# VectorE copies the index column of each expert scatter

**Profiler page.** One profiled execution on the slowest core, in us unless ns is written; L12 is line 12 of the kernel. 1 busy time (PEld: TensorE's weight loads), 2 busy tenths in 40 slices (PEclk: granted clock), 3 DMA queues, 4 the chain that ended last, 5 costly groups with the idle time before them and its releaser, 6 DMA issues. The chain is left out here.

```text
span 1181.7 us, 19755 instructions
## 1 busy us (share of the span) xinstructions
PE 1042.0 (88%) x6297; PEld 642.8 (54%) x6298; DVE 520.6 (44%) x1963; ACT 327.8 (28%) x854; POOL 275.0 (23%) x416
## 2 busy tenths in 40 slices
PE   8967579956968998999989999889999999999997
PEld 7962235533455555555556555565456655555553
DVE  6837887884672222222222222237865643121212
ACT  4624755771121111111111111234254420000000
POOL 1852021110002333333333333410030001121211
PEclk9977889977988999999999999989999999999999
DMA  8857005118515574767677565570030005000000
GB/s 321 241 126 248 1 0 176 65 55 207 205 38 183 156 223 146 230 196 248 177 248 248 174 204 151 178 207 0 1 143 1 2 1 160 1 1 0 14 14 28
DMA packets 74653, 148.28 MB, mean 125 GB/s; under 512 B 12930, under 2 KB 24970, under 8 KB 73758
## 3 DMA queue, kind: packets, MB, share of 16 engines
q1 hardware_dynamic: 63750, 129.11, 33.0%
q0 software_dynamic: 9520, 14.56, 6.1%
q10 hardware_dynamic: 1320, 3.84, 1.3%
HBM read 128.16 MB, written 19.33 MB: 125 GB/s over the span
## 5 line engine op out<-in xcount | busy, mean ns | idle before, releaser
L1412 ACT ACTIVATE att<-ba,b 128x64 f32<-128x64 f32 x180 | 41.7, 314 | 232.9 <-PE ba L1335 232.9
L1318 PE MATMUL ba<-shared,att 128*64 128x256 f32 x736 | 91.2, 391 | 0.0
L2536 PE MATMUL acc<-tiles 128*128 128x400 f32 x256 | 90.6, 505 | 0.0
L2602 DVE SCALAR_TENSOR_TENSOR tiles<-bf,shared 128x400 f32<-128x400 f32 x64 | 32.4, 568 | 129.9 <-PE bf L2521 129.6
L1318 PE MATMUL ba<-Wmem,att 128*64 128x256 f32 x672 | 84.6, 395 | 1.0 <-ACT att L1397 0.5
L1343 PE MATMUL ba<-shared,att 128*64 128x256 f32 x736 | 84.6, 383 | 0.3 <-ACT att L1412 0.3
L1343 PE MATMUL ba<-Wmem,att 128*64 128x256 f32 x704 | 79.7, 379 | 0.0
L1432 DVE TENSOR_TENSOR att<-ba,att 128x256 f32<-128x256 f32 x45 | 19.1, 425 | 135.8 <-PE ba L1343 135.8
L2495 PE MATMUL bf<-shared,Wmem 128*128 128x400 f32 x192 | 70.0, 501 | 2.3 <-PEq L53 1.6
L2536 PEld LDWEIGHTS acc<-tiles 128*128 128x128 f32 x256 | 47.1, 190 | 40.4 <-issue 8.6
L1427 DVE TENSOR_SCALAR att<-ba,b 128x64 f32<-128x64 f32 x180 | 38.7, 277 | 68.6 <-PE ba L1335 68.5
(11 more groups left out here) (412 smaller groups left out, 1881.6 us busy)
## 6 DMA issues: line engine op xcount, KB each, us to landing
Wmem<-in_W SPq DMA_DIRECT2D x16, 2048.0 KB, 9.2
shared<-in_W SPq DMA_DIRECT2D x16, 2048.0 KB, 9.1
cT<-in_ctxT SPq DMA_DIRECT2D x8, 1444.0 KB, 14.7
ctx_rows<-in_ctx SPq DMA_DIRECT2D x8, 1280.0 KB
Wmem<-in_Wkv SPq DMA_DIRECT2D x2, 2048.0 KB, 8.3
tiles<-in_WoT SPq DMA_DIRECT2D x4, 1024.0 KB
Wmem<-in_WiT SPq DMA_DIRECT2D x3, 1024.0 KB, 6.9
cost_mem<-dist SPq DMA_DIRECT2D x8, 330.6 KB, 5.0
```

Of the source, the lines that this page charges most:

```text
L1318: ins = pe.matmul(pa[part][h * Q:(h + 1) * Q, :], xT[:, k, :], w[:, k, h * HH + part * DQ:h * HH + (part + 1) * DQ], start=k == 0, stop=k ...
L1412: act.activation(hT[:, j, :], pt[0][:, n * P + half * Q:n * P + (half + 1) * Q], ACT.Relu, bias=b1[:, bass.ds((e + u) * HJ + j, 1)]).then_ ...
L2536: ins = pe.matmul(acc[k][:, 0:NT4], WoT[:, f, k * P:(k + 1) * P], hs[i % 4][:, :], start=f == 0, stop=f == FJ - 1)
L2602: dve.scalar_tensor_tensor((h1[i % 4], h2[i % 2])[k][:, :], bank[i % NBK][:, 0:NT4], 0.0, wb[k][:, g * NT4:(g + 1) * NT4], ALU.max, ALU.mu ...
```

**Starting point.**

- median of 3 runs: 1178.19 us (1177.99 to 1180.57)
- profiled execution, its own time: 1184.01 us
- its span: 1181.7 us
- PE busy: 1042.0 us, 88% of the span
- DVE busy: 520.6 us, 44%
- POOL busy: 275.0 us, 23%
- expert stage, 378 to 768 us: PE busy: 356.85 of 390.00 us
- the same: granted clock: 0.98 of full speed
- the same: share of the DMA engines, GB/s: 0.64, 176

**Computes.**

```python
def _L0_ffn_ref(x, gate, W1, b1, W2, b2):
    raw_gate = jax.nn.softmax(jnp.einsum('btd,de->bte', x, gate), axis=-1)
    _, topk_idx = jax.lax.top_k(raw_gate, TOP_K)          # 3 of 16
    mask = jax.nn.one_hot(topk_idx, raw_gate.shape[-1], dtype=raw_gate.dtype).sum(axis=2)
    gate_topk = mask * raw_gate
    gate_topk = gate_topk / jnp.maximum(jnp.sum(jnp.abs(gate_topk), axis=-1, keepdims=True), EPS)
    hidden = jax.nn.relu(jnp.einsum('btd,edh->bteh', x, W1) + b1)       # 512 -> 1024
    expert_out = jnp.einsum('bteh,ehd->bted', hidden, W2) + b2          # 1024 -> 512
    return jnp.einsum('bte,bted->btd', gate_topk, expert_out)

x = x + _L0_xattn_ref(ctx_1024, _layernorm(x, axis=-1))
x = x + _L0_ffn_ref(_layernorm(x, axis=-1), ...)
x = x + _L1_xattn_ref(ctx_1024, _layernorm(x, axis=-1), mask_BxS2_bk0, ...)
x = x + _L1_ffn_ref(_layernorm(x, axis=-1), ...)
```

**Modification.** VectorE copies the index column of the scatter, after the wait for the scatter that used the same buffer before and ahead of the product with the gate. GpSimd's copy and its wait for it are gone; its wait for `y_ok` now covers both.

```diff
-        def output(c, u, y, y_out, before):
+        def output(c, u, y, to_row, y_out, before):
             dve.wait_ge(y_mm, c)
             dve.tensor_tensor(raw, py, b2[u], ALU.add).then_inc(py_rd, 1)
+            dve.wait_ge(y_out, before)
+            dve.sem_inc(took, 1)
+            dve.tensor_copy(to_row[:, :], res["oidx"][:, bass.ds(c - 1, 1)])
             dve.wait_ge(py_rd, c + 1)
-            dve.wait_ge(y_out, before)
             dve.tensor_scalar(y, raw, res["gate_s"][:, bass.ds(c - 1, 1)], None, ALU.mult).then_inc(y_ok, 1)
...
-                    output(m + e + u, u, y_more, more_out, 16 * m)
+                    output(m + e + u, u, y_more, to_more, more_out, 16 * m)
...
-                output(m1 + e + u + 1, u, y_last, last_out, 16 * e + 16 * u + 16)
+                output(m1 + e + u + 1, u, y_last, to_last, last_out, 16 * e + 16 * u + 16)
...
         def scatter(c, y, to_row, y_out):
             pool.wait_ge(y_ok, c)
-            pool.tensor_copy(to_row[:, :], res["oidx"][:, bass.ds(c - 1, 1)]).then_inc(to_ok, 1)
-            pool.wait_ge(to_ok, c)
             pool.sem_inc(took, 1)
             pool.indirect_dma_start(out=half_rows(res["sum_d"]), out_offset=bass.IndirectOffsetOnAxis(ap=to_row[:, 0:1], axis=0),
                                     in_=y, in_offset=None, compute_op=ALU.add).then_inc(y_out, 16)
```

More of the change, by code:

```diff
@@ L1255, in expert_parts @@
     last_out, more_out, zeros = sem("last_out"), sem("more_out"), sem("zeros_e")
-    from_ok, to_ok = sem("from_ok"), sem("to_ok")
+    from_ok = sem("from_ok")
     took = sem("took_e")
```

**Effect.** Run time went down by 1.3%.

| | before | after |
|---|---|---|
| median | 1178.09 us (4 runs) | 1163.53 us (1158.77 to 1167.03, 4 runs) |
| ratio of the two | | 0.9873, 95% interval 0.9833 to 0.9913 |
| profiled execution, its own time | 1184.01 us | 1163.98 us |
| its span | 1181.7 us | 1161.6 us |
| expert stage, first to last output | 387.70 us | 371.14 us |

The change makes the kernel faster by 14.6 us, 1.3%; 26 us were forecast. Between the profiled executions lie 20 us. Of these 3.5 us lie ahead of the first output of the stage (378.52 against 375.00 us from the start), where the two programs do the same. Behind the last output nothing differs (415.5 us in both). The other 16.6 us lie in the stage.

The account below looks back on a forecast made before the run. The prediction took the expert stage to be held up by gathers that GpSimd issues late; 23 us from waits plus about 3 us from the clock made 26 of 1178.2 us, so 1152 us, range 1143 to 1166.

Parts of the forecast that it names:

- The largest term of the sum: Expert stage: 1.0 us taken from each of TensorE's 23 waits for a gather, 23 us of the 26 us forecast.
- Who bounds the stage: Expert stage: TensorE is stopped by the gather of the next rows, issued late by GpSimd; 29.9 us idle in 23 waits.
- How much leaves GpSimd's path: Ahead of each scatter: copy (0.18 us) and idle wait (0.8 us) both go, about 1.0 us in each of 45 chunks.
- VectorE's copy, priced at 0.1 us of delay for each output: Expert stage: VectorE's copy can run while it waits for its own addition; priced at 0.1 us.
- A gather behind two scatters in a row: Example chunk: two scatters in a row each late by 1.0 us, so this gather moves about 2 us; others 1 us.
- The sum of 23 us from 23 waits: TensorE's waits for gathers: 23 waits of 1.3 us on average, 1.0 us taken from each, 23 us.
- The clock, 3 us from fewer long stalls: TensorE's matmuls behind long stalls: sixteen took 3.07 us at a lowered clock; fewer such stalls give back about 3 us.
- The rival that was named: Expert stage: weight loads set the gather's landing, stalls stay, VectorE's copy costs 4.5 us, time 1183 us; slower: 0.02.

**Why the prediction was right in its direction and too large.**

The measured time, 1163.5 us, lies in the predicted range of 1143 to 1166 us, near its upper end and 11.5 us above the figure that was forecast. The largest term of the sum was over twice too large, so it is partly luck that the range still held the result.

The main cause of the 14.6 us: GpSimd's scatters go out 0.36 us sooner after the output, and so the gathers behind them go out earlier too. TensorE's idle time in the expert stage fell from 31.4 to 21.2 us. Most of that, 7.9 us, lies in the 14 stalls at gathers that are issued beside a 2 MB load of W1. On average these gathers went out 0.43 us behind the load's issue before and go out 0.21 us ahead of it after, and their rows reach TensorE 7.31 and 6.75 us after it. The rest of the gain is that TensorE's clock fell less often, which the runs size only loosely. With VectorE's copy kept and GpSimd's put back, waited for, the kernel took 1177.7 us, as before. With all but 64 KB of each W1 load left out the change gained 0.8 us in the expert stage in place of 16.6 (and the whole kernel took 1150.4 us with the change and 1146.6 us without it, most of that difference ahead of the stage).

- **Who bounds the stage: right.** The prediction put the loss on gathers that GpSimd issues late. TensorE waited 29.9 us for them in 23 waits before, and 19.8 us in 22 waits after. The busy time that TensorE needs for the stage's matmuls at full clock is about 346 us (measured in both kernels with small loads), against a stage of 387.7 us before.

- **How much leaves GpSimd's path: the step that failed.** The prediction said that the change "takes both, about 1.0 us, out of GpSimd's chain", the copy's 0.18 us and the 0.8 us idle behind it. The profile named GpSimd's own copy as what ended that idle time, and this was read as its cost. After the change GpSimd is idle 0.8 us ahead of the scatter still: from the end of the output to the scatter it took 1.16 us before and takes 0.80 after. Only 0.36 us are gone, the copy and the 0.17 us until it started. With two copies, each waited for, the gap between the copies was 0.17 us and that ahead of the DMA 0.80 again; with a copy that nothing waits for 0.57 us of idle time stayed. So most of the 0.8 us goes with the indirect DMA itself. The Trainium skill ("Perfetto Trace Analysis", DMA Instruction — SWDGE (GPSIMD)) says that such an instruction has no profiler start marker, as it reads no tensor, and that its end is where the last DSP has written its descriptors; the start that a trace shows for it need then not be the moment at which its waits were met. The 0.8 us that stay here fit this.

- **VectorE's copy, priced at 0.1 us of delay for each output: it costs none.** It takes 0.14 us and lies in the time in which VectorE waited for its own addition. The output starts 0.57 us after the start of the addition with the change, and 0.67 us after it without. So the scatter as a whole moved by 0.36 + 0.10 = 0.46 us against TensorE's work.

- **A gather behind two scatters in a row "moves by about 2 us": it moved by half.** The one that was read for the prediction, with a stall of 2.90 us behind it, went from 0.91 us behind the load of W1, which TensorE's progress releases, to 0.13 us ahead of it, 1.04 us. One where a single scatter stands ahead went from 0.22 behind to 0.25 ahead, 0.47 us.

- **The sum of 23 us from 23 waits: mis-sized by the same step.** The prediction took 1.0 us from each wait of TensorE for a gather. 23 times 0.46 us are 10.6 us, and TensorE's idle time fell by 10.1 us. That the two agree so well is in part chance, as the waits don't shrink by the same amount: the 14 beside a load of W1 lost 0.56 us on average, single ones up to 1.9 us and some nothing. The longest stall after the change, 2.46 us, was 2.41 us before, although its gather moved from 0.24 us behind the load to 0.21 us ahead of it; why it stays is open.

- **The clock, 3 us from fewer long stalls: right in direction, its size not settled.** In the profiled executions TensorE's busy time in the stage fell by 6.4 us, which makes 10.1 + 6.4 = 16.6 us with the idle time (both rounded). In the 9 us behind the 2.90 us stall the granted clock was 0.84 before, a mix of its two levels of 1.2 and 2.4 GHz; behind the 1.00 us stall of the same chunk it is 1.00 after. The clock fell behind five stalls of the stage before and behind one after, and stalls over 1.5 us fell from 8 to 1. But the kernel in which GpSimd's copy was put back beside VectorE's, as slow as the one before, was busy for 351.8 us in the stage against 356.3 before and 349.9 after: by it the clock gave 1.9 us and not 6.4. Its stall of 3.17 us left the clock at 1.00, so one pair of profiled executions doesn't settle the clock's share.

- **The rival that was named, that the weight loads set the gather's landing and not its issue: half right.** It would have had the stalls stay, and the time at 1183 us. The loads do make the gathers long. With W1 cut to 64 KB, TensorE turned the rows of the same 14 gathers 5.1 us after their issue on average in the kernel before, in place of 6.9. And they blunt what an earlier or a later issue is worth. Three gathers stood within 0.02 us of the load's issue before and go out 0.40 to 0.45 us ahead of it after; their rows came only 0.05 to 0.25 us earlier. With two copies by GpSimd ahead of each scatter, each waited for, the gathers went out 0.42 us later than before on average, and their rows came no later (7.22 us after the load's issue against 7.31). In between, from just ahead of the load to 0.9 us behind it, the issue does count: the gather 0.91 us behind brought its rows 8.48 us after the load's issue, and went 0.13 us ahead, 6.58 us after it. So the change, which moved gathers out of this stretch (13 of 14 behind the load before, none after), gained 14.6 us, where a path longer by 0.35 us lost next to nothing (1181.1 us). The time from a gather's own issue to its rows did not become shorter by it (6.88 us before, 6.96 after). That it is the order of the two issues that sets this stretch is read from these figures and not shown; no run changed the order alone.

  The Trainium skill ("DMA: Bandwidth & Descriptors", SWDGE vs HWDGE vs iDMA) says that GpSimd's transfers and those of the other engines lie in different queues of a DMA engine, which takes turns among them. The trace agrees as far as it goes: a gather beside a load of 2 MB is slowed by it, but its rows come before that load has landed (8.2 us or more from the issue of a W1 load to its landing after the change, 8.4 in the median, against 6.75 us on average for the rows).

**What to carry to other kernels.**

Idle time ahead of an indirect DMA on GpSimd isn't the price of what is named as its releaser: look whether the same gap stands ahead of other such DMAs whatever they wait for, and count only what is beyond it. A small transfer that the tensor engine needs soon is best issued ahead of a big prefetch that the same progress releases. Here 0.64 us on average at that place took 0.56 us from each stall, and 1.9 us from the longest; without the big loads the same shift was worth 0.8 us in the whole stage. Before one reads a difference of busy times off a pair of profiles, one does well to see how far each execution lies from the median of its kernel. Before one sums waits, one does well to see which big load lies beside each of them.

**What the runs showed that was not expected.**

- The start of an indirect DMA can run under the instruction ahead of it: a 0.18 us copy that isn't waited for made the way to the scatter only 0.13 us longer, one that is waited for 0.36 us.
- A later issue of a gather hardly makes its rows later once it is well behind a 2 MB load. With two extra copies, each waited for, a gather 1.47 us behind the load had its rows at TensorE after 6.00 us; with one, the same gather 0.85 us behind the load took 7.90 us.
- TensorE's clock doesn't follow the length of a stall alone: it fell behind stalls of 1.68 and 1.88 us in the kernel before, and stayed at 1.00 behind one of 3.17 us in the kernel in which both engines copy.
- The time isn't proportional to the delay: path 0.80, 0.93, 1.16 and 1.51 us gave 1163.5, 1166.1, 1177.7 and 1181.1 us. The largest step lies where most of the gathers change from ahead of the W1 loads to behind them (0, 5, 11 and 14 of 14 behind).
